# Mixer banks read by ScalarE alone, a coarser order on VectorE, and absolute values taken by ScalarE

**Profiler page.** How to read it: one execution, slowest core, us unless ns; L and a number is a source line. 1 busy time by engine, 2 the same in 40 slices (tenths; PEclk the granted TensorE clock), 3 DMA queues, 4 the chain that set the end, 5 groups by cost and what they waited for, 6 DMA issues and landing times.

```text
span 908.0 us, 10028 instructions; the slowest of 8 cores (896.1 to 908.0 us)
## 1 busy us (share of the span) xinstructions
PE 713.8 (79%) x3004; PEld 305.3 (34%) x3004; DVE 659.7 (73%) x1085; ACT 380.8 (42%) x505; POOL 8.8 (1%) x20
## 2 busy tenths in 40 slices
PE   2039489779778665477896784999996999999997
PEld 0014134334333222122343231444442444444443
DVE  1754487795979598799989989869967459966221
ACT  1114465976694456179885362533320023300000
POOL 1100000000000000000000000000000000000000
PEclk9559789968777677689999896999998999999999
DMA  8999906666432021399777255840000000000001
GB/s 159 330 222 205 271 3 131 196 204 205 145 95 91 1 76 40 91 314 318 251 258 243 95 179 164 246 136 1 1 13 24 35 23 1 1 35 36 35 35 46
DMA packets 32884, 112.52 MB, mean 124 GB/s; under 512 B 3776, under 2 KB 4032, under 8 KB 32832
## 3 DMA queue, kind: packets, MB, share of 16 engines
q1 hardware_dynamic: 30528, 101.40, 35.1%
q0 software_dynamic: 2304, 10.49, 7.1%
HBM read 113.97 MB, written 8.39 MB: 135 GB/s over the span
## 4 chain that ended last, share of the span: by engine, by line
PE 44%; DVE 24%; DMA 13%; issue 12%; ACT 6%; DVEq 1%; SPq 1%; ACTq 0%
PE PB L429 17%; PE PB L415 14%; DMA WA<-modU 10%; PE PB L380 9%; DVE PB L950 3%; DVE RM L964 2%; DVE RN L965 2%; DVE TB L882 2%; DVE WB L850 2%; ACT TB L588 1%; PE PB L442 1%; DVE X L863 1%; DMA HT<-w2U 1%; DVE HT L804 1%; PE PB L445 1%
## 5 line engine op out<-in xcount | busy, mean ns | idle before, releaser
L380 PE MATMUL PB<-HT,R 128*128 128x512 bf16 x768 | 199.3, 429 | 64.7 <-DVE HT L817 47.5
L429 PE MATMUL PB<-R,WB 128*128 128x512 bf16 x1024 | 231.8, 389 | 11.8 <-DVE WB L885 11.8
L415 PE MATMUL PB<-HT,WA 128*128 128x512 bf16 x768 | 168.4, 382 | 0.0
L429 PEld LDWEIGHTS PB<-R,WB 128*128 128x128 fp8e4 x1024 | 101.7, 100 | 140.3 <-issue 26.8
L380 PEld LDWEIGHTS PB<-HT,R 128*128 128x128 bf16 x768 | 81.9, 107 | 180.5 <-issue 139.6
L616 ACT ACTIVATE R<-PB,CPF 128x512 bf16<-128x512 f32 x128 | 87.5, 684 | 97.9 <-DVE PB L950 97.7
L950 DVE SCALAR_TENSOR_TENSOR PB<-PB,WSV,BSX 128x512 f32<-128x512 f32 x128 | 96.3, 755 | 14.6 <-PE PB L415 14.4
L415 PEld LDWEIGHTS PB<-HT,WA 128*128 128x128 fp8e4 x768 | 75.5, 98 | 91.9 <-issue 2.8
L415 PE MATMUL PB<-WB,WA 128*128 128x512 bf16 x256 | 66.1, 412 | 30.2 <-DVE WA L885 30.2
L990 DVE SCALAR_TENSOR_TENSOR OUTS<-PB,GBW,BSH 128x512 f32<-128x512 f32 x32 | 24.0, 749 | 83.3 <-PE PB L429 83.1
L757 DVE SCALAR_TENSOR_TENSOR WA<-WA,SIL 128x1024 f32<-128x1024 f32 x40 | 48.5, 1222 | 40.2 <-DMA WA<-modU 40.2
(11 more groups left out here) (120 smaller groups left out, 631.7 us busy)
## 6 DMA issues: line engine op xcount, KB each, us to landing
WA<-modU SPq DMA_DIRECT2D x40, 512.0 KB, 14.7
WA<-w1U SPq DMA_DIRECT2D x36, 512.0 KB, 6.2
WB<-w2U SPq DMA_DIRECT2D x32, 512.0 KB, 5.5
WB<-w1U SPq DMA_DIRECT2D x28, 512.0 KB, 6.8
HT<-w2U SPq DMA_DIRECT2D x22, 512.0 KB, 5.0
out_img<-OUTS SPq DMA_DIRECT2D x32, 256.0 KB, 2.5
R<-wm POOLq DMA_DIRECT2D x8, 768.0 KB, 27.9
SIL<-w2U SPq DMA_DIRECT2D x10, 512.0 KB, 5.1
```

What stands on the lines that cost most here:

```text
L380: mm = e.matmul(PB[3 * (m % 2) + g], WF[:, c * 3072 + g * 1024 + k * 128: c * 3072 + g * 1024 + (k + 1) * 128], kc(HTB[t % 2], k), start=( ...
L415: mm = e.matmul(bank, W1Q[:, i * 1024 + k * 128: i * 1024 + (k + 1) * 128], kc(XQ[t], k), start=(k == 0), stop=(k == KC - 1))
L429: mm = e.matmul(bank, W2Q[:, d * 4096 + c * 128: d * 4096 + (c + 1) * 128], kc(H1[t % 2], c), start=(c == 0), stop=(c == HC - 1))
```

**Starting point.**

| | before |
|---|---|
| median of 3 runs | 905.82 us (904.28 to 906.43) |
| the profiled execution | 909.56 us, its slowest core's span 908.0 us |
| spans of the 8 cores | 896.1 to 908.0 us |
| busy, of the span: TensorE / VectorE / ScalarE | 713.8 us (79%) / 659.7 us (73%) / 380.8 us (42%) |
| chain that ended last | TensorE 44%, VectorE 24%, DMA 13%, issue 12%, ScalarE 6% |
| VectorE on the running maximum and minimum of the hidden layer (L964, L965) | 50.2 and 50.5 us |
| VectorE on evicting the first layer (L950) | 96.3 us |
| VectorE on the gate maximum out of PSUM (L827) | 24.0 us |

**Reference program.**

```python
mod = (silu(c) @ wmod).reshape(8, 6, 1, 1024)      # sa, ca, ga, sb, cb, gb
ga, gb = sign(g) * max(|g|, 0.25)
h = layernorm(x) * (1 + ca) + sa
x = x + ga * minGRU(h)          # f, i, h~ = h @ W_f, W_i, W_h; then a scan over tokens
h = layernorm(x) * (1 + cb) + sb
x = x + gb * FFN(h)             # 1024 -> 4096 -> gelu -> 1024

# minGRU: f' = sigmoid(log sig(i) - log sig(f) ...), value = g(h~) * (1 - f'),
#         g(v) = max(v + 0.5, sigmoid(v));  state = f' * state + value
# FFN layers are "bitlinear": weights to {-1, 0, 1} * mean|W|,
#   activations to 8-bit integers by the largest |a| of each token:
s = max(|a|, axis=-1);  aq = round(a * 127 / s) * (s / 127)
y = aq @ Wq + b
```

**Patch.** The three banks of a mixer step are now read by ScalarE alone: beside the sigmoid of the h~ bank it writes a copy with the bias plus 0.5 to bf16 (GU), and VectorE takes the maximum once per half tile from SBUF. TensorE waits for each bank by itself (s_mx). VectorE's list in the mixer is ordered by half tiles instead of by steps. The first loads come in another order. WSV, the weight scale of the first layer, is multiplied into the row BSX instead of at each eviction. ScalarE writes the absolute values of four hidden chunks at a time (AB), and VectorE keeps one running maximum of 1024 columns in place of a maximum and a minimum of 512. The first 18 units of the second layer's weights use slots of WB. Left out below: declarations of buffers and semaphores, and ScalarE's and TensorE's statistics moved by one step.

```diff
--- before.py
+++ after.py
...
@@ -131,7 +132,9 @@
     GF = [WB[:, 0:2048], R1[:, 24576:28672].bitcast(F32)]
     GI = [WB[:, 2048:4096], R1[:, 28672:32768].bitcast(F32)]
     GH = [WB[:, 4096:5120].bitcast(BF16), WB[:, 5120:6144].bitcast(BF16)]
+    GU = [OUT2.bitcast(BF16), BSH2.bitcast(BF16)]
     XQ = [Q0, HTB[0], HTB[0], HTB[0]]
+    AB = [HTB[1][:, 0:2048], HTB[1][:, 2048:4096]]
     LXM = DG.bitcast(BF16)
     LXN = LN
     D1 = LN[:, 0:NT]
...
@@ -207,9 +211,13 @@
            for i in range(8)]
     sg_ = [Slot(f"sg{i}", WB[:, i * 1024:(i + 1) * 1024],
                 (s_x2, 28 if i < 5 else 32)) for i in range(6)]
-    sk_ = [Slot("sk0", HTB[1][:, 0:2048].bitcast(F32), (s_mix, 96)),
-           Slot("sk1", HTB[1][:, 2048:4096].bitcast(F32), (s_mix, 96)),
+    sg_ += [Slot(f"sg{i}", WB[:, i * 1024:(i + 1) * 1024], (s_f1, 32))
+            for i in (6, 7)]
+    sk_ = [Slot("sk0", HTB[1][:, 0:2048].bitcast(F32), (s_hm, 16)),
+           Slot("sk1", HTB[1][:, 2048:4096].bitcast(F32), (s_hm, 16)),
            Slot("sk2", SIL, (s_mod, 48))]
+
+    W2B_SLOT = (2, 3, 4, 5, 6, 7, 2, 3, 4, 5, 6, 7, 4, 5, 6, 7, 6, 7)
     STREAM = [("mod", j) for j in range(24)]
     for j in range(16):
         STREAM += [("w1a", 2 * j), ("w1a", 2 * j + 1), ("mod", 24 + j)]
@@ -226,6 +234,8 @@
         STREAM.append(u)
         if u[0] == "w1b" and u[1] < 4:
             place(u, sa_[4 + u[1]])
+        elif u[0] == "w2b" and u[1] < len(W2B_SLOT):
+            place(u, sg_[W2B_SLOT[u[1]]])
         elif u[0] == "w2b":
             place(u, sk_[n_k % 3])
             n_k += 1
@@ -242,7 +252,7 @@
     BLOCKS = [(1, 0), (1, 1), (2, 0), (1, 2), (2, 1), (1, 3), (2, 2), (2, 3)]
 
     RING = {}
-    freed = [(s_fi, 31, s_g, 31)] * 3 + [(s_fi, 32, s_g, 32)] * 3
+    freed = [(s_mx, 91 + g) for g in range(6)]
     n_r = 0
     for st, t in BLOCKS:
         for i in range(HC if st == 1 else KC):
@@ -265,8 +275,8 @@
 
     def round_ticks(kind, t):
 
-        first = {("x", 1): -1, ("h", 0): 1, ("x", 2): 8, ("h", 1): 18,
-                 ("x", 3): 8, ("h", 2): 18, ("h", 3): 1}[(kind, t)]
+        first = {("x", 1): -1, ("h", 0): 3, ("x", 2): 8, ("h", 1): 18,
+                 ("x", 3): 8, ("h", 2): 18, ("h", 3): 3}[(kind, t)]
         return first, first + 3, first + 4, first + 7, first + 7
 
     ROUND_BLOCK = {("x", 1): 0, ("h", 0): 1, ("x", 2): 2, ("h", 1): 2,
@@ -282,10 +292,10 @@
     XQ_AT = {(0, 8): 1, (2, 17): 2, (4, 17): 3}
     HQ_AT = {}
     for g in range(8):
-        HQ_AT[(1, 10 + 5 * g // 2)] = (0, g)
+        HQ_AT[(1, 12 + 5 * g // 2)] = (0, g)
         HQ_AT[(3, 4 * g)] = (1, g)
         HQ_AT[(5, 4 * g)] = (2, g)
-        HQ_AT[(6, 10 + 2 * g)] = (3, g)
+        HQ_AT[(6, 12 + 2 * g)] = (3, g)
 
 
     def program_sync(e):
@@ -295,8 +305,10 @@
         e.dma_start(out=ONEF, in_=onef).then_inc(s_const, 16)
         for i, u in enumerate(STREAM):
             ap, sm, _, free = UNIT[u]
+            if u == ("mod", 16):
+                e.wait_ge(s_wm[3], 16)
             if u == ("w1a", 0):
-                e.wait_ge(s_wm[5], 16)
+                e.wait_ge(s_wm[6], 16)
             if free is not None:
                 e.wait_ge(free[0], free[1])
             e.dma_start(out=ap, in_=unit_dram(u)).then_inc(sm, 16)
@@ -316,13 +328,12 @@
 
     def program_gpsimd(e):
         load_x(e, 0)
+        e.wait_ge(s_mod, 6)
         load_wm(e, 0)
         load_wm(e, 1)
-        e.wait_ge(s_mod, 10)
         load_wm(e, 2)
-        load_wm(e, 3)
         load_x(e, 1)
-        for i in range(4, 8):
+        for i in range(3, 8):
             load_wm(e, i)
         load_x(e, 2)
         e.wait_ge(s_mix, 30)
@@ -356,24 +367,23 @@
         pe_stats(e, misc, 0)
         for m in range(32):
             t, c = m // 8, m % 8
-            if t < 3 and c == 2:
+            if t < 3 and c == 3:
                 pe_stats(e, misc, t + 1)
-            if m == 22:
+            if m == 23:
                 pe_stats(e, misc, 4)
-            if m == 26:
+            if m == 27:
                 pe_stats(e, misc, 5)
-            if m == 28:
+            if m == 29:
                 pe_wsum(e, misc, 0)
-            if m == 29:
+            if m == 30:
                 pe_transposes(e, misc, "x", 0)
             if m == 31:
                 pe_diag(e, misc, "x", 0)
             if t == 0:
                 e.wait_ge(s_wm[c], 16)
-            if m >= 2:
-                e.wait_ge(s_fi, m - 1)
-                e.wait_ge(s_g, m - 1)
             for g in range(3):
+                if m >= 2:
+                    e.wait_ge(s_mx, 3 * (m - 2) + g + 1)
                 for k in range(KC):
                     if c == 0 and g == 0:
                         e.wait_ge(s_h, 8 * t + k + 1)
@@ -401,8 +411,6 @@
     def ring_free(e, key):
         bank, free = RING[key]
         e.wait_ge(free[0], free[1])
-        if len(free) == 4:
-            e.wait_ge(free[2], free[3])
         return PB[bank]
 
     def pe_f1(e, t, i):
...
@@ -521,6 +529,10 @@
                     act_round(e, 2, i - 27)
                 if b == 2 and i + 5 < HC:
                     act_round(e, 2, i + 5)
+                if st == 1 and i >= 4 and i % 4 == 0:
+                    act_habs(e, t, i // 4 - 1)
+                if i == 0 and b >= 1 and BLOCKS[b - 1][0] == 1:
+                    act_habs(e, BLOCKS[b - 1][1], 7)
                 if st == 1:
                     act_gelu(e, t, i)
                 if b == 0 and i >= 8 and i % 2 == 0:
@@ -547,20 +559,21 @@
         if c == 0 and n >= 2:
             e.wait_ge(s_x2, 4 * (n - 1))
         e.wait_ge(s_mix, 3 * m + 1)
-        e.activation(kc(GH[s], c), PB[pb], AF.Sigmoid, bias=BHV[:, ch:ch + 1]
-                     ).then_inc(s_sh, 1)
+        e.activation(kc(GH[s], c), PB[pb], AF.Sigmoid, bias=BHV[:, ch:ch + 1])
+        e.activation(kc(GU[s], c), PB[pb], AF.Identity,
+                     bias=BH05[:, ch:ch + 1]).then_inc(s_mx, 1)
         if c == 0 and n >= 1:
             act_forget(e, n - 1)
         e.wait_ge(s_mix, 3 * m + 2)
         e.activation(kc(GF[s], c), PB[pb + 1], AF.Sigmoid,
-                     bias=BFV[:, ch:ch + 1])
+                     bias=BFV[:, ch:ch + 1]).then_inc(s_mx, 1)
         e.wait_ge(s_mix, 3 * m + 3)
         e.activation(kc(GI[s], c), PB[pb + 2], AF.Sigmoid,
-                     bias=BIV[:, ch:ch + 1]).then_inc(s_fi, 1)
+                     bias=BIV[:, ch:ch + 1]).then_inc(s_mx, 1)
 
     def act_logs(e, n):
         s = n % 2
-        e.wait_ge(s_fi, 4 * n + 4)
+        e.wait_ge(s_mx, 12 * n + 12)
         e.activation(GF[s], GF[s], AF.Ln, bias=TINY)
         e.activation(GI[s], GI[s], AF.Ln, bias=TINY).then_inc(s_ln, 1)
@@ -606,8 +619,12 @@
             if t >= 2:
                 e.wait_ge(s_oa, 8 * (t - 1))
         e.activation(B127, PB[6], AF.Identity)
-        e.activation((BSX if kind == "x" else BSH)[t % 2], PB[7], AF.Identity
-                     ).then_inc(s_row, 1)
+        if kind == "x":
+            e.wait_ge(s_ws, 1)
+            e.activation(BSX[t % 2], PB[7], AF.Identity, scale=WSV[:, 0:1]
+                         ).then_inc(s_row, 1)
+        else:
+            e.activation(BSH[t % 2], PB[7], AF.Identity).then_inc(s_row, 1)
 
     def act_gelu(e, t, i):
         e.wait_ge(s_ev, 32 * t + i + 1)
@@ -615,6 +632,16 @@
             e.wait_ge(s_f2, 8 * (t - 1))
         e.activation(kc(H1[t % 2], i), PB[RING[(1, t, i)][0]], AF.Gelu,
                      bias=B1V[:, i:i + 1]).then_inc(s_gelu, 1)
+
+    def act_habs(e, t, g):
+        n = 8 * t + g
+        e.wait_ge(s_gelu, 32 * t + 4 * g + 4)
+        if n >= 2:
+            e.wait_ge(s_hm, n - 1)
+        if t >= 2 and g == 0:
+            e.wait_ge(s_t2, HC)
+        e.activation(AB[n % 2], H1[t % 2][:, g * 2048:(g + 1) * 2048], AF.Abs
+                     ).then_inc(s_ab, 1)
 
 
     def program_vector(e):
@@ -633,58 +660,51 @@
         e.tensor_scalar(BH05, BHV, 0.5, None, ALU.add
                         ).then_inc(dv.sem, dv.one())
         dve_affine(e, dv, 0)
-        for m in range(32):
-            t, c, n = m // 8, m % 8, m // 4
-            if m == 31:
-                dve_xquant(e, dv, 0)
-            if m % 4 == 0 and n >= 1:
+        for n in range(8):
+            t, h = n // 2, n % 2
+            if n == 7:
+                dve_wscale(e, dv, 0)
+            if n >= 1:
                 dve_diff(e, n - 1)
-            dve_gate(e, m)
-            if m % 4 == 0 and n >= 1:
-                dve_value(e, dv, n - 1)
-            if m % 4 == 1 and n >= 1:
-                dve_scan(e, dv, n - 1)
-            if m % 4 == 2 and n >= 1:
-                dve_residual(e, dv, n - 1)
-            if m < 4:
-                dve_mod(e, 16 + 2 * m)
-                dve_mod(e, 17 + 2 * m)
-            if m == 4:
-                dve_sign_gate(e, dv, GA, 2)
-            if 10 <= m < 26:
-                dve_mod(e, 14 + m)
-            if t < 3:
-                if c == 0:
-                    dve_square(e, t + 1)
-                if c == 3:
```

(167 more changed lines are left out.)

**Predicted.** Bounds: modulation rows at the start, PSUM bank hand-offs in the mixer, VectorE in the first feed-forward blocks. Gains of 8, 20, 15 and 3 us, less 8 us for the last half tile, made 38 off 906: 868 us, range 846 to 892.

**Outcome.** Change in run time: -2.7%.

| | before | after |
|---|---|---|
| median | 905.25 us (4 runs, 904.28 to 906.43) | 881.12 us (4 runs, 880.63 to 881.76) |
| ratio, 95% interval | | 0.9733 (0.9716 to 0.975) |
| profiled execution, slowest core's span | 909.56 us, 908.0 us | 880.63 us, 879.1 us |
| spans of the 8 cores | 896.1 to 908.0 us | 870.8 to 879.1 us |

The kernel is 24 us faster, 2.7%.

A forecast was written before the change was run, and what follows sets the result against it.

The forecast's parts named there:

- the first loads: Start of the kernel, where VectorE waits for the modulation rows: the new load order was to bring 8 us.
- the blocks up to 600 us: First feed-forward blocks: VectorE relieved of about 0.5 us a tick for 64 ticks, ScalarE the new limit, so only 15 us gained.
- the mixer: Mixer stage, where no engine is full and the engines hand PSUM banks to each other: 20 us gained.
- no bank waits for VectorE's maximum any more: Mixer: gate maximum taken off PSUM, 32 instructions of 749 ns become 8 of some 1.22 us, about 14 us less VectorE.
- a third back: Mixer: of TensorE's 5 us standing and some 10 us clock loss per 50 us, a third regained over 200 us.
- The last half tile, 8 us back: End of mixer: gate, value, scan and residual fall behind the feed-forward part's quantisation, costing 8 us, also for weight slots they free.
- Later blocks: Feed-forward after 600 us, where TensorE bounds nearly all: 3 us gained.
- The absolute values: Feed-forward part: ScalarE pays 32 absolute values of 2048 columns, twice 1.06 us each, 67 us.
- the maxima: Feed-forward part: VectorE's 240 maxima and minima, 100 us, become about 60 maxima of 1024 columns, some 40 us.

**Why the prediction was right, and where its sum was off.**

The direction was right and the measured 881.1 us lies in the range of 846 to 892 us, but the forecast gain was 38 us and the measured one 24, and the terms were off in both directions. That the sum missed by no more is partly luck: the first loads and the blocks up to 600 us, booked with 23 us together, brought nothing and 3, and the mixer brought 14 more than its 20. Stage by stage the numbers below are means of the 8 cores in the profiled executions, which differ by 28 us.

**The main cause of the measured outcome is VectorE's coarser order in the mixer, taken together with ScalarE reading the banks alone.** With the freed banks alone the kernel before took 897.6 us; the whole change with VectorE's list put back in the order by steps took 897.2 us; with both it takes 881.1 us. So the order is worth 16 us, the banks 7, and the rest together about nothing. The order was taken together with the statistics, which TensorE and ScalarE now do one step later, and the two were not tried apart. Nor was the order tried without the banks: while VectorE had to empty a bank at every step, its list was tied to the steps.

What the order does is read from TensorE's waits between its first mixer matmul and its first of the feed-forward part, in us:

| TensorE waits for | before | banks alone | steps' order put back | after |
|---|---|---|---|---|
| the next tile's squares and affine (VectorE) | 22.4 | 29.9 | 41.5 | 0.0 |
| a bank to be read (gates) | 16.7 | 13.2 | 2.1 | 28.7 |
| the weight scale and quantisation | 12.9 | 11.9 | 12.1 | 5.2 |
| the first ternary unit (the gap) | 14.1 | 9.6 | 9.7 | 21.2 |

With the new order the mixer's last matmul ends 26.5 us earlier than with the steps' order (296.7 for 323.2 us). Not all of it is kept, because the residual of the last half tile, which frees a buffer that the next block's weights need, now stands further down VectorE's list: it starts 15.0 us earlier (344.8 for 359.8 us), and by the same 15 us block (1,1) begins earlier (415.4 for 430.5). In all kernels with the full work of the first blocks, block (1,1) begins 68 to 71 us after this residual starts.

The prediction said of the freed banks that no bank waits for VectorE's maximum any more. That holds, but TensorE waits for banks all the same, and longer than before (28.7 us for 16.7), now for ScalarE. How the banks alone bring 7 us is not one mechanism, as far as the traces show. On the four cores whose clock over the mixer had been 0.81 to 0.82, TensorE is busy 204.2 us up to the feed-forward part in place of 222.5, at 0.87 to 0.88, and does not wait less; on the other four, at 0.87 to 0.88 before, it is busy 202.9 us in place of 207.7 and waits some 5 us less. Why the clock was lower on four cores is open. The Trainium skill's page "TensorE: Matmul & The Clock Gate", in "Part 1: The HAM clock gate", says that the engine is throttled unless it is active, with 1.2 and 2.4 GHz as its two states; the trace after the change agrees so far that the clock was 1.00 where TensorE was busy without a pause (700 to 800 us) and 0.54 while it did nothing from 301 to 321 us.

**First loads, 8 us forecast: nothing.** With the old load order put back the kernel took 880.0 us. That the modulation rows hold the kernel up at the start was right; that the new order brings them earlier was not. VectorE's product of the 16th row, after which the mixer can start, ends at 61.9 us after the change and at 58.6 before, and that of the 24th at 103.8 and 103.2 us (102.6 with the old loads put back). In all three TensorE then stands, through ScalarE, for what VectorE does behind the 24th row: 9.3 us after the change, up to 109.0 us in the mean, and 11.5 us, up to 107.9, with the old loads. So what the start loses or gains, this wait gives back. The chain that ended last holds 42.7 us of these loads in one piece before and 33.7 us after. On the slowest core after the change, VectorE, ScalarE and TensorE have

```profile
102.78 1.23 DVE L779 SCALAR_TENSOR_TENSOR WA<-WA,SIL 128x1024 f32<-128x1024 f32 x1 [0.47 <-DMA WA<-modU]
104.46 0.70 DVE L821 TENSOR_TENSOR PB<-PB,RB 128x512 f32<-128x512 f32 x1
105.25 0.58 ACT L551 ACTIVATE PB<-PB 128x512 f32<-128x512 f32 x1 [9.94 <-DVE PB L821]
108.42 0.68 ACT L563 ACTIVATE BSH<-PB,BH 128x512 bf16<-128x512 f32 x1
109.25 15.03 PE L390 MATMUL PB<-HT,R 128*128 128x512 bf16 x56 [9.86 <-ACT BSH L563]
```

The idle time of VectorE itself does not measure this: it was 28.4 us for these rows before and is 62.1 us after, since the gates no longer fill it. The groups from 50 to 420 us of the changed kernel, where this row answers to L757 before:

```profile
L779 DVE SCALAR_TENSOR_TENSOR WA<-WA,SIL 128x1024 f32<-128x1024 f32 x27 | 32.6, 1222 | 62.1 <-DMA WA<-modU 62.1
```

**Mixer, 20 us forecast: 34 us in the traces' means** (267.4 to 233.7 us; before, 271.1 us on the four cores with the lower clock and 263.6 on the others). The term was under-sized, because "a third back" was a guess at the clock and the waits for layer norm work were not looked at: they stood in the waits before (9.3 us beside the start for the affine and 10.2 for the squares on the slowest core).

**The last half tile, 8 us back: 7 us, and by the slots, not by the first product.** The forecast put gate, value, scan and residual behind the quantisation that starts the feed-forward part, and named the weight slots that they free. The residual starts 48.1 us after the mixer's last matmul, where it had been 41.1 us. TensorE's gap between the mixer and its first product of the feed-forward part grew by 7.1 us too, but that is not the cost: with two ternary units moved ahead, the gap fell from 21.2 to 4.0 us and the kernel took 881.5 us, the same. What sets block (1,0) here is VectorE's serial list up to the residual of the last half tile, which frees the buffer for the tenth weight unit. On VectorE's timeline of the changed kernel that is

```profile
348.62 2.73 DVE L883 SCALAR_TENSOR_TENSOR X<-R,GAt,X 128x512 bf16<-128x512 f32 x4
```

and on ScalarE's the unit that had waited for it

```profile
356.90 1.15 ACT L601 ACTIVATE TB<-WB,INV 128x1024 bf16<-128x1024 f32 x1 [18.26 <-DMA WB<-w1U]
```

With the ternary units ahead, this residual stood at 349.38 us and block (1,1) began at 420.65 us, against 420.42. Before the change the residual stood at 373.33 us.

**The blocks up to 600 us, 15 us forecast: 3 us** (260.1 to 257.4 us for the three). This is the step whose reasoning failed. The prediction named the new limit, ScalarE, and still booked a gain. The sum could have been made from the rows: ScalarE was busy 43.10 of 50 us, so 8.5 us in each 4 ticks of 9.9 us, and an added 1.9 us makes 10.4; the period became 10.3. It then ran with no gap, 49.50 of 50 us from 400 to 450 us, and block (1,0) took 97.5 us where it had taken 96.6. Block (1,1) gained 4.4 us, and block (2,0) nothing. With the minimum and maximum put back on VectorE the kernel took 882.0 us, so moving this work was a trade without profit; with the absolute values left out altogether it took 871.3 us, so the 61.3 us of ScalarE for them cost 10 us. The absolute values had been forecast at 67 us and the maxima at some 40 (41.3 measured).

**Later blocks, 3 us forecast: 2 us** (301.4 to 299.4).

What stays open, beside the clock of the four cores and the place of the statistics: block (2,0) took 88.0 to 90.9 us in every kernel, whatever was taken from VectorE or loaded earlier; nothing was tried on it. How the eviction's 8.4 us less (96.3 to 87.9 us) and the new weight slots share in what little the feed-forward part gained was not tried either. The 16 us of the order are measured with the new loads in place; whether it is worth the same with the old ones was not tried.

**What to carry to other kernels.**

When an engine's list is shared by a chain that is needed at every step and by work for the next tile, look at what the consumer waits for at each tile's start: taking the per-step duty off that engine is worth less by itself (7 us here) than the freedom it gives to put the next tile's work first (16 us more). Before moving work between two engines, add it to the busy time of the receiving one in the stage where it lands: VectorE lost 60 us and the kernel gained nothing by that, because ScalarE was already 86% busy there. A gap on the engine that does the most work is not a cost until one knows which chain ends behind it; filling it by 17 us here changed nothing.

**What the runs showed of the hardware.**

Cores that run the same program in one execution can be granted different clocks: before the change, four of the 8 cores, two of each die, had 0.81 to 0.82 over the mixer and needed 270 to 272 us for it, and the other four 0.87 to 0.88 and 262 to 265 us. So a window of the slowest core says little of the others, and busy time is no measure of work done: from 200 to 250 us the slowest core was busy 44.85 us for 165 matmuls at 0.77, and another core 41.77 us for 180 at 0.90. VectorE's multiplication with both tensors (694 ns for 512 columns out of PSUM, float32) is 61 ns cheaper than the form with a per-partition scale as well (755 ns). The mixer's start did not depend on which loads came first by more than 4 us (59.3 and 63.0 us in the mean), and the end of the mixer did not depend on it at all (297.0 and 296.7), as VectorE's product of the 24th row ended at 102.6 and 103.8 us.
